# Score stacks read in halves, subtractions moved to VectorE, and a lead of 11 turns

## What was changed

The low parts of the second halves are subtracted on VectorE instead of GpSimd. Steps 8 and 9 and their maxima join the first entries, and the steps' lead over the probabilities is 11 turns instead of 12. A stack of the first quarter is copied in two halves, and the first step waits for the first halves alone. Words are made two to four turns ahead of their transfer, three index loads move ahead of the mask rows, the second context is loaded in turn 3, the second mask multiplication of the values moves to turn 5, and the small table steps of VectorE change places.

```diff
@@ -69,16 +69,16 @@
 PAIRS = 2
 TURNS = PAIRS * STEPS
 QTURNS = TURNS // 4
-LEAD = 12
+LEAD = 11
 RINGS = 2
 
 
 
-FIRST_STEPS = ((8,), (9,), (10,), (11, 12), (13, 14), (15,), (16,), (17,), (18, 19), (20,), (21,), (22,), (23, 24))
+FIRST_STEPS = ((10,), (11,), (12,), (13,), (14,), (15,), (16,), (17,), (18, 19), (20,), (21,), (22,), (23,))
 EARLY = 6
 NEXT_JOBS = {9: "k", 11: "q", 15: "v", 19: "v", 23: "k", 25: "q"}
 STACK_TURNS = (4, 5)
-MAX_TURNS = ((6, 13, 20, 28), (4, 12, 20))
+MAX_TURNS = ((6, 13, 21, 29), (5, 13, 21))
 
 TWICE = (57, 59, 61)
 LOOK_TURN = sorted(TWICE + tuple(range(0, 63)))
@@ -87,8 +87,8 @@
 def first_entries():
 
     steps = [("step", 0, n) for n in range(QTURNS)]
-    return ([("q", 0, 0), ("k", 0, 0), ("qs", 0, 0), ("ks", 0, 0), ("mask", 0, 0)] + steps
-            + [("ks", 0, 1), ("max", 0, 0), ("qs", 0, 1)])
+    return ([("q", 0, 0), ("k", 0, 0), ("mask", 0, 0), ("qs", 0, 0), ("ks", 0, 0)] + steps
+            + [("ks", 0, 1), ("max", 0, 0), ("qs", 0, 1), ("step", 0, 8), ("step", 0, 9)])
 
 
 def entries_of(b, m):
@@ -141,7 +141,8 @@
 
 
 def words_turn(k):
-    return spread_turn(k // 2) - 2 + k % 2
+    j = k // 2
+    return spread_turn(j) - (4, 2 if j % 2 else 3)[k % 2] if j > 2 else k % 2
 
 
 def wait(eng, sem, value):
@@ -281,6 +282,8 @@
     ring_act = sem("ring_act")
     hold_done = sem("hold_done")
     hold_out = sem("hold_out")
+    half_stacked = sem("half_stacked")
+    half_taken = sem("half_taken")
     v_rdy = sem("v_rdy")
     look_done = sem("look_done")
     look_out = sem("look_out")
@@ -502,7 +505,6 @@
             sp.wait_ge(max0_in, 32)
             sp.wait_ge(hold_done, len(HELD))
             load_rows(1)
-            load_context(1, 1)
             stack(0, 2, 0)
 
             def load_group(n):
@@ -516,6 +518,8 @@
                     for j in range(REPS, -(-GROUPS // 2)):
                         if spread_turn(j) == b * TURNS + turn:
                             spread_words(sp, j)
+                    if turn == 3 and not last:
+                        load_context(1, 1)
                     if turn == STACK_TURNS[b]:
                         stack(b, 3, b * TURNS)
                     if turn in (2, 10, 18, 26):
@@ -592,6 +596,8 @@
             pool.dma_start(mask_rows.rearrange("b s j t -> (b s j) t"), zero[:, 0, :]).then_inc(blank_out, 16)
             for k in range(IDXS):
                 load_indices(k)
+            for k in range(IDXS, 2 * IDXS):
+                load_indices(k)
             pool.wait_ge(mparts_rdy, 1)
             pool.wait_ge(mlow_rdy, 1)
             pool.wait_ge(blank_out, 16)
@@ -603,19 +609,12 @@
                     at = 32 * side + 64 * (QMASK, KMASK)[side][j]
                     pool.dma_start(mask_rows[:, side, j:2 * D:D, :],
                                    mz[at:at + B, :].unsqueeze(1).to_broadcast([B, 2, T])).then_inc(mrow_out, 16)
-            for k in range(IDXS, FIRST_GROUPS):
-                load_indices(k)
-            for k in range(FIRST_GROUPS, FIRST_GROUPS + IDXS - 1):
-                load_indices(k)
             mask_values(0, 0, 0)
             pool.wait_ge(max0_in, 32)
             pool.wait_ge(mrow_out, 16 * (2 * MASKS + B))
             for s in (2, 3):
                 spread_mask(pool, 0, s)
             load_indices(FIRST_GROUPS + IDXS - 1)
-            for cuts, name in enumerate("kq"):
-                cut_low(pool, (name, 0, 1), 2 + cuts)
-            mask_values(0, 0, 1)
 
             def send_inverse(b, half):
 
@@ -666,6 +665,8 @@
                 for turn in range(TURNS):
                     if turn == 0:
                         load_tm(b, par)
+                    if b == 0 and turn == 5:
+                        mask_values(0, 0, 1)
                     if turn == 8 and not last:
                         inv_std(b + 1)
                     if turn % QTURNS == 0 and (b > 0 if turn == 0 else not last):
@@ -729,9 +730,14 @@
             def take_stack(e):
 
                 name, _, s = e
+                out = {"ks": ks, "qs": qs}[name]
+                if s == 0:
+                    act.wait_ge(half_stacked, 1 + (name == "ks"))
+                    act.activation(out[:, 0, 0, :].bitcast(F32R), place_of(e)[:, 0, :], ACT.Copy).then_inc(half_taken, 1)
                 filled(act, e)
-                act.activation({"ks": ks, "qs": qs}[name][:, s // 2, 2 * (s % 2):2 * (s % 2) + 2, :].bitcast(F32R),
-                               place_of(e), ACT.Copy).then_inc(ring_act, 1)
+                first = int(s == 0)
+                act.activation(out[:, s // 2, 2 * (s % 2) + first:2 * (s % 2) + 2, :].bitcast(F32R),
+                               place_of(e)[:, first:2, :], ACT.Copy).then_inc(ring_act, 1)
 
             act.wait_ge(ones_set, 1)
             for b in range(B):
@@ -783,8 +789,8 @@
             for k in range(3):
                 make_words(act, k)
             raise_part(("k", 0, 1))
+            make_diagonals()
             make_words(act, 3)
-            make_diagonals()
             take_stack(("ks", 0, 1))
             max_rows(act, 0)
             take_stack(("qs", 0, 1))
@@ -1002,22 +1008,22 @@
             norm_stats(0)
             normalise(0)
             mask_high()
+            table_scale()
+            table_picked()
             dve.wait_ge(bias_in, 16)
             take_rows(0, 0, 0, "q")
             mask_low()
             cut_high(("q", 0, 0), 0)
             take_rows(0, 0, 0, "k")
             cut_low(dve, ("q", 0, 0), 0)
-            cut_high(("k", 0, 0), 1)
-            cut_low(dve, ("k", 0, 0), 1)
-            table_scale()
-            table_picked()
-            take_rows(0, 0, 1, "k")
-            table_parts()
-            table_diagonals()
             full(("mask", 0, 0))
             dve.tensor_copy(mcol[:].rearrange("p b j -> p (b j)"), place_of(("mask", 0, 0))[:, 0:B * 4]
                             ).then_inc(ring_out, 1)
+            cut_high(("k", 0, 0), 1)
+            cut_low(dve, ("k", 0, 0), 1)
+            table_parts()
+            table_diagonals()
+            take_rows(0, 0, 1, "k")
             for n in range(QTURNS):
                 maxima(0, n)
             take_max(0, 0)
@@ -1025,9 +1031,11 @@
                 take_v(0, 0, half)
             for t in range(2):
                 hot(0, t)
+            take_rows(0, 0, 1, "q")
             cut_high(("k", 0, 1), 2)
-            take_rows(0, 0, 1, "q")
-            cut_high(("q", 0, 1), 3)
+            cut_low(dve, ("k", 0, 1), 2)
+            for n in (8, 9):
+                maxima(0, n)
 
             def f_norm(n, par):
 
@@ -1082,7 +1090,10 @@
                     for k in range(1, GROUPS):
                         if hot_turn(k, 0) == b * TURNS + m:
                             hot(k, 0)
-                    if m == 29 and not last:
+                    if m == 0 and not last:
+                        cut_high(("q", 0, 1), 3)
+                        cut_low(dve, ("q", 0, 1), 3)
+                    if m == 30 and not last:
                         table_unscale()
                     if m == 7 and not last:
                         norm_stats(b + 1)
@@ -1196,6 +1207,8 @@
                                   parts[:, part, :].bitcast(F32R), start=part == 0, stop=False)
                     ins = pe.matmul(ps[:, pair, :], msel[:, int(name == "k"), :].bitcast(F32R), mz.bitcast(F32R),
                                     start=False, stop=True)
+                    if s == 0 and pair == 0:
+                        ins.then_inc(half_stacked, 1)
                 return ins
 
             def fill(e):
@@ -1209,10 +1222,12 @@
                     ins = pe.transpose(place_of(e)[:, 0:B * 4], mask_sq[:], ident[0:B * 4, 0:B * 4])
                 if name == "step":
                     s, i = n // QTURNS, n % 4
-                    if n % QTURNS == 0 and by_dma(b, s):
+                    if by_dma(b, s) and n % QTURNS == 0:
                         pe.wait_ge(stack_in[s], by_dma(b, s) * NSTACK)
                         pe.wait_ge(mask_set[s], by_dma(b, s) * 32)
-                    elif n % QTURNS == 0:
+                    elif (b, n) == (0, 0):
+                        pe.wait_ge(half_taken, 2)
+                    elif b == 0 and n in (4, QTURNS):
                         drained(pe, ("ks", b, s))
                         drained(pe, ("qs", b, s))
                     ins = pair_scores(place_of(e), qs, ks, s // 2, 2 * (s % 2) + n % QTURNS // 4, i * P)
@@ -1254,7 +1269,7 @@
                 fill(e)
                 if e == ("k", 0, 0):
                     project(*HELD[0]).then_inc(hold_done, 1)
-                if e == ("mask", 0, 0):
+                if e == ("ks", 0, 0):
                     project(*HELD[3], pieces=(1,))
                 if e[0] == "step" and e[2] in (1, 2, 3, 4):
                     ins = project(*HELD[1], pieces=(e[2] - 1,))
```

## What the kernel has to compute

```python
def xattn(target, source, target_mask, source_mask, Wq, bq, Wk, bk, Wv, bv):   # B = 16, SIZE 256, T = S = 512
    q = einsum('oc,bct->bot', Wq, target) + bq;  k, v = the same of source     # 16 heads of 16 channels
    dot = einsum('bhdt,bhds->bhts', q, k) / 4
    mask = target_mask[:, :, :, None] * source_mask[:, :, None, :]
    dot = mask * dot - (1.0 - mask) * 1e6
    amap = softmax(dot, axis=-1) * mask
    return einsum('bhts,bhds->bhdt', amap, v).reshape(b, 256, t)

def ffn(x, lut, gate_idx, up_idx, down_idx):        # hidden 512, inter 1376, lut of 16 values
    gate = x @ lut[gate_idx].T;  up = x @ lut[up_idx].T
    return (silu(gate) * up) @ lut[down_idx].T

x = x + xattn(layernorm(x), ctx, mask, mask, ...)
x = x + ffn(layernorm(x), ...)
```

## Baseline

| what | before |
|---|---|
| time, median of 3 (lowest to highest) | 293.19 us (292.35 to 305.33) |
| the profiled execution: time, span | 292.06 us, 290.3 us |
| spans of the 8 cores | 286.7 to 290.3 us |
| TensorE busy | 272.9 us (94%) |
| VectorE, ScalarE, GpSimd busy | 197.6, 146.7, 77.7 us |
| row maxima L905 (64) | 1219 ns each |
| first probability pair ps_t starts | 32.84 us |
| the 16 look-up matmuls started at 40.99 us | 1.90 us |
| the 16 look-up matmuls started at 45.14 us | 1.05 us |
| mask of the second key half, of the second query half | 0.41 us, 2.53 us |

### Its profile

The page is one execution under the profiler, slowest core; times in us unless marked ns, Lnnn a source line. Parts: engine busy times, 40 slices in busy tenths (PEclk is TensorE's granted clock), DMA queues, the critical chain, the costliest instruction groups (busy, mean ns, idle before and its releaser), DMA issues.

```text
span 290.3 us, 6153 instructions; the slowest of 8 cores (286.7 to 290.3 us)
## 1 busy us (share of the span) xinstructions
PE 272.9 (94%) x2448; PEld 141.8 (49%) x2448; DVE 197.6 (68%) x331; ACT 146.7 (51%) x221; POOL 77.7 (27%) x114
## 2 busy tenths in 40 slices
PE   8999769889899999999999997999899999999995
PEld 2456423233245333333333332446788656888764
DVE  6689898988976977998989975830564551444311
ACT  1373556656766768787787887686111020111100
POOL 7490570041331315473131610131240000000000
PEclk9999989999999999999999999999999999999999
DMA  6938699934399456789876686221113010000001
GB/s 140 251 83 271 209 244 318 300 105 173 110 272 273 136 181 208 178 264 289 239 215 202 225 268 208 67 67 50 47 36 111 0 37 37 0 3 2 0 36 37
DMA packets 23132, 42.75 MB, mean 147 GB/s; under 512 B 4716, under 2 KB 6964, under 8 KB 23104
## 3 DMA queue, kind: packets, MB, share of 16 engines
q1 hardware_dynamic: 16384, 27.73, 29.4%
q0 software_dynamic: 5024, 13.69, 18.0%
q10 hardware_dynamic: 1696, 0.94, 1.2%
HBM read 16.84 MB, written 2.51 MB: 67 GB/s over the span
## 4 chain that ended last, share of the span: by engine, by line
PE 63%; DVE 11%; DMA 9%; issue 8%; SPq 3%; ACT 2%; POOL 2%; ACTq 1%; DVEq 0%; POOLq 0%
PE ps_j L1172 10%; PE ps_u L1332 9%; PE ps_d L1349 9%; PE ps_g L1332 9%; PE ps_s L1180 6%; PE ps_o L1241 5%; DVE mx L905 4%; DVE onehot L916 3%; PE ps_t L1180 3%; PE ps_o L1250 3%; DMA spread<-words 3%; PE ps_s L1155 3%; DMA den_rows<-rden 2%; SPq L415 2%; DMA rows<-den_rows 1%
## 5 line engine op out<-in xcount | busy, mean ns | idle before, releaser
L905 DVE TENSOR_REDUCE mx<-ps_s 128x2 f32<-128x1024 f32 x64 | 76.7, 1219 | 5.7 <-PE ps_s L1180 5.3
L759 ACT ACTIVATE probs<-ps_t 128x1024 f32<-128x1024 f32 x64 | 65.5, 1023 | 27.5 <-PE ps_t L1180 27.2
L1172 PE MATMUL ps_j<-onehot,diag 128*32 128x512 fp8e4 (+1 forms) x1008 | 66.4, 384 | 5.4 <-DVE onehot L916 4.1
L916 DVE TENSOR_SCALAR onehot<-spread,bits 128x1024 uint32<-128x1024 uint32 (+1 forms) x66 | 48.6, 774 | 4.6 <-DMA spread<-words 3.0
L766 ACT ACTIVATE w<-ps_j 128x512 f16<-128x512 f32 (+1 forms) x63 | 37.6, 597 | 7.0 <-PE ps_j L1172 6.1
L1172 PEld LDWEIGHTS ps_j<-onehot,diag 128*32 128x32 f16 x1008 | 21.4, 96 | 39.3 <-issue 16.6
L810 ACT ACTIVATE sil<-ps_g,scales 128x256 f32<-128x256 f32 (+1 forms) x22 | 10.4, 473 | 49.3 <-PE ps_g L1332 46.2
L1241 PE MATMUL ps_o<-probs,vt 128*17 128x512 f32 x256 | 34.2, 609 | 0.1
L1180 PE MATMUL ps_s<-ks,qs 64*128 64x512 f32 x128 | 31.2, 487 | 2.4 <-DVE mx L905 2.1
L1332 PE MATMUL ps_u<-xt,w 128*128 128x256 f16 (+1 forms) x264 | 32.4, 273 | 1.0 <-DVE hf L1113 1.0
L1332 PE MATMUL ps_g<-xt,w 128*128 128x256 f16 (+1 forms) x264 | 32.4, 273 | 0.0
(11 more groups left out here) (145 smaller groups left out, 234.7 us busy)
## 6 DMA issues: line engine op xcount, KB each, us to landing
spread<-words SPq DMA_DIRECT2D x64, 256.0 KB, 4.6
idx_sb<-idx POOLq DMA_DIRECT2D x32, 256.0 KB, 4.7
ks<-kp SPq DMA_DIRECT2D x12, 128.0 KB, 3.2
qs<-qp SPq DMA_DIRECT2D x12, 128.0 KB, 3.9
xn<-x SPq DMA_DIRECT2D x2, 512.0 KB, 4.1
cm<-ctx SPq DMA_DIRECT2D x2, 512.0 KB, 9.0
num<-o_sb SPq DMA_DIRECT2D x32, 32.0 KB
rows<-x POOLq DMA_DIRECT2D x4, 256.0 KB, 3.7
```

The source lines that it names most:

```text
L759: act.activation(probs[:, g % 2, 2 * pp:2 * pp + 2, :], ps_t[:], ACT.Exp, scale=0.25).then_inc(exp_done, 1)
L905: dve.tensor_reduce(mx[:, s % 2, col:16:8], place_of(("step", b, n)), X, ALU.max).then_inc(ring_out, 1)
L916: ins = dve.tensor_scalar(onehot[:, k % 2, t, :, 0:n], half, (3, 1)[t], bits16[:].bitcast(U32), (ALU.logical_shift_left, ALU.logical_shift ...
L1172: ins = pe.matmul(look_place(n)[Q * g:Q * g + Q, 0:wide], diag[:, part, e, :], ones[:, e // 2:2 * wide:2], start=e == 0, stop=e == LQ - 1)
```

## Forecast, written ahead of the run

TensorE was taken as full over most of the attention stage, VectorE's chain as the bound in 32 to 44 us. Gains of 2.3, 0.5 and 0.7 us made 3.5 us off 293.19: 289.7 us, range 287.0 to 292.0 us.

## On the chip

Run time went up by 1.5%.

| what | before | changed |
|---|---|---|
| time, median (runs of one comparison) | 299.12 us (292.35 to 305.33, 4 runs) | 296.45 us (295.87 to 308.22, 4 runs) |
| ratio to before, 95% interval | | 1.0154 (1.0114 to 1.0194) |
| profiled execution: time, span | 292.06, 290.3 us | 296.03, 294.2 us |
| TensorE busy | 272.9 us (94%) | 273.8 us (93%) |

The change made the kernel 1.5% slower. The two medians of this comparison stand the other way round, since two of four executions before (305 us) and one of four changed (308 us) were disturbed; the ratio leaves them out, and the others took 292.35 and 293.19 us before and 295.87 to 296.87 us changed. Later comparisons gave 292.82 us (22 runs) and 292.25 us (7 runs) for the kernel before.

The account below looks back on a forecast made before the run.

Parts of the forecast that it names:

- it costs nothing that I can see: Queues, turn 3: loading the second context later, like making words earlier, was put at no visible cost.
- The start: Ahead of the first score pair: stacks pair by pair and table steps in VectorE's mask wait save 0.7 us.
- The first turns: 32 to 44 us: fuller TensorE avoids most of 1.7 us slow clock, 2.3 us; VectorE's lead gives perhaps 0.5 us.
- third look-up near 41 us: First turns: it starts no earlier, but with two more score pairs (2 x 0.45 us) behind TensorE.
- VectorE two maxima ahead: Up to turn 8: two maxima taken out of the crowded first turns, worth perhaps 0.5 us.
- the earlier words: Words made more turns ahead of their transfer: said to cost nothing visible.
- The parts: VectorE, first turns: subtraction costs 0.68 us each, mask gets back about 2.1 us (to 0.43), one-hots 0.9 us.
- The clock: 32 to 44 us: the clock falls to 0.75; most of the 1.7 us of slow clock would be avoided.
- A lead of 11 moves no work: Steps' lead over the probabilities, all turns: shortening it was counted as no gain or loss in the sum.
- The strongest way to slower: First probability pair 1 us later, second one-hot behind last subtraction, late maxima 0.1 us in 40 turns: 296.5 us; slower by over 2%: 0.04.

## Afterwards

### Why the prediction was wrong

**Main cause.** The second context's load (512 KB, with 256 KB of mask rows) was moved from ahead of the turns to turn 3, and I had written that it costs nothing that I can see. It costs the most. The row maxima of the second quarter are sent some 7.5 us later into queues that are still full, and turn 8 waits for them. From their issue to the pair that needs them it took 6.0 us, 3.1 before; the gap ahead of turn 8 (from the probability pair of turn 7 to that of turn 8, median of the cores) grew from 4.1 to 7.0 us. TensorE stood idle meanwhile, its clock fell to the half level, and turn 9 was 1.5 us longer as well. With the load put back alone the kernel took 293.93 us, ratio to before 1.0034 (1.0004 to 1.0064) instead of 1.0154, and the gap was 4.0 us. With that move alone made in the kernel before, it took 295.25 us, ratio 1.0090 (1.0057 to 1.0122), and the gap was 5.8 us. It was not the words: with their turns put back the gap stayed at 7.3 us. The Trainium skill, "DMA: Bandwidth & Descriptors", section "Issuing engines are not separate DMA queues", says that transfers issued by the scalar, sync and gpsimd engines run on the same 16 engines and interleave. The trace agrees: the maxima were issued by ScalarE, the context by SyncE, and the DMA share while the maxima were under way was 1.04 for 6 us where it had been 0.80 for 4 us.

**The start, forecast 0.7 us faster: 1.4 us late at the first stack product.** I had put the table steps into VectorE's wait for the mask. Their own wait, for the transfer that brings the table, I did not look up: in the kernel before it never showed, as they came at 16 us. On the changed kernel's slowest core VectorE stood 2.25 us for it, with the query rows behind. With the table steps put back alone the first stack product started at 15.1 us instead of 16.4, and the kernel took 294.52 us, ratio 1.0080. Between the first stack product and the first score pair the changed kernel is 0.4 us faster (with the table steps put back 0.2 us); that the halved copies give it is likely, but they were not tried alone.

**The first turns, forecast 2.3 and 0.5 us faster: near in size by luck.** I expected the third look-up near 41 us, TensorE kept busier ahead of it, most of 1.7 us of half clock saved, and VectorE two maxima ahead up to turn 8. From turn 0 to turn 7 the cores needed 18.7 us instead of 21.3, 2.6 less; but steps 8 and 9 stand ahead of turn 0, which came 1.2 us later behind the first score pair than before, so that 1.4 us is left from the first score pair on. And that 1.4 us hangs on the late load: with the load put back it is 34.7 us from the first score pair to turn 7, with the table steps put back too 35.1, against 34.9 before and 33.5 changed. With the load early, ScalarE meets words in its line whose indices haven't landed, and turn 4 waits: its gap was 3.3 us with load and table steps put back, 1.6 changed, 2.0 before. So the earlier words, put at nothing as well, are not free beside an early load.

The parts were sized rightly: the mask went from 2.53 to 0.42 us, a subtraction on VectorE takes 0.69 us, and the third and fourth one-hot took 0.9 us less together. The Trainium skill, "SBUF — State Buffer", section "SBUF: two separate sides", speaks of a port pair shared by VectorE and GpSimd, which the one that starts first locks for a whole instruction. The 2.53 us beside GpSimd's work and 0.42 us without it agree with a lock, but not with the subtraction as its first holder: on the slowest core the mask had started at 34.97 us, while GpSimd was issuing transfers, and the subtraction started at 35.90 us:

```profile
35.90 1.30 POOL L438 TENSOR_TENSOR o_sb<-o_sb 128x512 f32<-128x512 f32 x1
```

The clock did not come as forecast. The third look-up took 1.05 us on all cores (before, 1.90 us on three and 1.41 us on a fourth), but started at 42.7 us instead of 40.9, and the clock now fell between 36 and 39 us on six of the eight cores (on five between 39 and 43 us before), so that the first look-up of the turns took 1.90 us on these six. The wait had only moved: on the slowest core TensorE stands 1.6 us at 39 us for VectorE's maxima, which now have those of steps 8 and 9 among them.

**"A lead of 11 moves no work".** It moves waits. Turns 28 to 32 took 12.8 us instead of 10.9, since the step, its maximum and the transfer of the quarter's maxima all come a turn later. With the transposition alone a turn earlier the time stayed (ratio 1.0121 with 1.0060 to 1.0182) and the wait went from turns 30 and 32 to turn 29.

**The sum.** Forecast 289.7 us, that is 3.5 us faster; it became 1.5% slower, outside the range. The load and the table steps make up the slowdown: with both put back the kernel took 291.82 us, ratio 0.9976 (0.9942 to 1.0009), an effect of the rest that can't be told from none. By the cores' median ends (288.4 us before, 291.7 changed) the load put back alone gives 3.5 us, the table steps alone 1.0, both 4.4. The kernel with both put back is then 1.1 us ahead of the one before, not 3.5, and not where I looked for it: its first score pair (19.2 us) and its turn 7 (54.3 us, 54.1 before) come no earlier, and it gains 1.7 us in turns 9 to 24 and 1.1 us in turns 32 to 48, less 1.4 us from turn 24 to 32. Which part of the change shortened those turns wasn't tried. The strongest way to slower that I had named gave 296.5 us, from steps 8 and 9 pushing the first probability pair back by 1 us and a wait each turn from the shorter lead. The first came (1.2 us), the second isn't what made the kernel slower: that the time is near what came is luck.

Open: what the lead of 11 costs or gives by itself, what the steps 8 and 9 cost, and what the earlier words give with the load early; none of these was tried alone.

### What to carry to other kernels

A transfer that is moved away from one crowded spot may land in another: before calling it free, look in the DMA view and the windows at what small, awaited transfer follows within its landing time (here 8.5 us) on any queue. Before steps are moved into an engine's wait, look up what they wait for themselves, since in the old order a wait that was always over doesn't show. And if work goes ahead of a pipeline to fill a gap, the reduction that must follow it comes along and may be the next wait.

### What the runs showed of the hardware

- Transfers of row maxima of 8 KB took, from issue to use, 3.1 us beside a DMA share of 0.80 and 6.0 us beside one of 1.04 (times are medians over the cores, shares those of the slowest cores).
- An idle stretch cost twice here. During the 4.47 us of waiting at turn 8 TensorE's clock fell to its half level (granted clock 0.52 over 62 to 68 us), and the 16 look-up matmuls behind it took 1.90 us instead of 1.05. The time at half clock, as the mean over the cores without the last microseconds, was 2.6 us before, 9.0 us changed, and 5.1 us with the load put back.
- VectorE's bit mask of 128x512 took 2.53 us beside GpSimd's work and 0.42 us when that was gone; of the one-hot builds, the first stayed at 1.15 us, beside GpSimd's product with the values' mask, and the third and fourth fell from 0.85 and 1.53 us to 0.74 and 0.75 us (medians over the cores). On one core of the kernel before the mask took 0.54 us, but the pair of one-hot builds behind it 4.37 us instead of 2.29: there the wait seems to have fallen on another instruction.
